# Moving the feed-forward's scale arithmetic and one query cast from VectorE to GpSimd

## What was changed

VectorE no longer makes the three small operations of the row's quantising step: it signals as soon as the largest magnitude is there, and GpSimd makes four in their place (the factor, the clipped maximum, its reciprocal by a power of -1, and the product). Part 1 of the split queries is cast on GpSimd, between the other parts. In the prologue of the second attention the sum of the next tile's rows stands behind the root and the queries of the tile ahead, and no longer in front of them.

```diff
@@ -85,7 +85,7 @@
         CO = sb("CO", [128, C_END])
         identf = CO[:, C_ID:C_ID + 128]
         identb = sb("identb", [128, 128], bf16)
-        negroot = sb("negroot", [128, 1])
+        negroot = sb("negroot", [128, 2])
         NV = sb("NV", [128, 2 * NP0 * (128 + 128)])
 
         N = NV[:, 0:2 * NP0 * 128].rearrange("p (c h n) -> p c h n", c=2, h=NP0)
@@ -206,7 +206,7 @@
         TG = wide[:, D:D + F1]
         HG = wide[:, D + F1:D + F1 + 2 * FT * 128].rearrange("p (u n) -> p u n", u=2)
         XQT = sb("XQT", [128, 2, 2, 128], bf16)
-        xscale = sb("xscale", [128, 2, 4])
+        xscale = sb("xscale", [128, 2, 5])
         hscale = sb("hscale", [128, 2, 3])
         HQT = sb("HQT", [128, FT, 128], bf16)
 
@@ -888,7 +888,8 @@
             ch = Chain(dve, dve_own)
             link = ch.link
 
-            nc.vector.memset(negroot[:, :], -0.5).then_inc(setup_done, 1)
+            nc.vector.memset(negroot[:, 1:2], -1.0)
+            nc.vector.memset(negroot[:, 0:1], -0.5).then_inc(setup_done, 1)
             nc.vector.memset(ones[:, :], 1.0)
             nc.vector.memset(magic[:, 0:1], MAGIC)
             nc.vector.memset(magic[:, 1:2], -MAGIC)
@@ -1225,9 +1226,6 @@
                     maxima1(b + 2, u, 0)
                 if rows:
                     spread(b + 1, v)
-                if query:
-                    dve.wait_ge(xr_ready, b + 4)
-                    nc.vector.tensor_copy(q6[:, :, :, 1, :], heads(xq[:, 1, :])).then_inc(xm_ready, 1)
 
             for b in range(-3, 2):
                 attend1(b, b % 2)
@@ -1271,30 +1269,20 @@
                 if rows:
                     dve.wait_ge(rstd_ready, 2 * B + 3 + b)
                     dve.wait_ge(centred, b + 3)
-                    top0 = mark(nc.vector.tensor_reduce(xs[:, 0:1], XF[:, u, :], AX.X, ALU.max,
-                                                        apply_absolute_value=True))
+                    nc.vector.tensor_reduce(xs[:, 0:1], XF[:, u, :], AX.X, ALU.max,
+                                            apply_absolute_value=True).then_inc(xmax_ready, 1)
                 if cur:
                     reach(top1)
 
                     dve.wait_ge(xfactor_ready, b + 1)
                     top1 = mark(nc.vector.tensor_scalar(hs[:, 0:1], hs[:, 0:1], xs[:, 3:4], EPS, ALU.mult, ALU.max))
-                if rows:
-                    reach(top0)
-                    top0 = mark(nc.vector.tensor_scalar(xs[:, 0:1], xs[:, 0:1], rstd[:, u, :], EPS, ALU.mult, ALU.max))
                 if cur:
                     reach(top1)
                     inv1 = mark(nc.vector.reciprocal(hs[:, 1:2], hs[:, 0:1]))
-                if rows:
-                    reach(top0)
-                    nc.vector.reciprocal(xs[:, 1:2], xs[:, 0:1]).then_inc(xmax_ready, 1)
                 if cur:
                     reach(inv1)
                     nc.vector.tensor_scalar(hs[:, 1:2], hs[:, 1:2], xs[:, 3:4], 127.0, ALU.mult,
                                             ALU.mult).then_inc(hscale_ready, 1)
-                if rows:
-                    dve.wait_ge(xmax_ready, b + 3)
-                    nc.vector.tensor_scalar(xs[:, 1:2], xs[:, 1:2], rstd[:, u, :], 127.0, ALU.mult,
-                                            ALU.mult).then_inc(xstep_ready, 1)
                 if more:
                     var = mark(nc.vector.bn_stats(st[:, 1 - u, :], X[:, b + 3, :]))
                 if more:
@@ -1320,7 +1308,7 @@
             for b in range(-1, 2):
                 feed(b, b % 2)
             with dve.Fori(1, B // 2 - 2) as i:
-                ch.enter(i - 1, 14)
+                ch.enter(i - 1, 10)
                 for u in range(2):
                     feed(i * 2 + u, u)
                 ch.leave(B // 2 - 3)
@@ -1614,7 +1602,7 @@
             def root(b, u):
 
                 pool.wait_ge(var_ready, b + 1)
-                nc.gpsimd.tensor_tensor(rstd[:, u, :], veps[:, u, :], negroot[:, :], ALU.pow).then_inc(rstd_ready, 1)
+                nc.gpsimd.tensor_tensor(rstd[:, u, :], veps[:, u, :], negroot[:, 0:1], ALU.pow).then_inc(rstd_ready, 1)
 
             def keys(b, u):
 
@@ -1640,7 +1628,7 @@
                 added, first, key, cur, placing = turn_has(b, -2, 3, 2, 0, -3)
                 if added:
                     pool.wait_ge(var2_ready, b - 1)
-                    nc.gpsimd.tensor_tensor(rstd[:, 2, :], veps[:, 2, :], negroot[:, :],
+                    nc.gpsimd.tensor_tensor(rstd[:, 2, :], veps[:, 2, :], negroot[:, 0:1],
                                             ALU.pow).then_inc(rstd2_ready, 1)
                 if placing:
                     scatter(b - 3, s, 0)
@@ -1712,6 +1700,7 @@
                     nc.gpsimd.tensor_copy(Q6[:, u, :, :, t, :], heads(xq[:, 0, :])).then_inc(q6_ready, 1)
                 pool.wait_ge(xr_ready, b + 1)
                 hold(pool)
+                nc.gpsimd.tensor_copy(Q6[:, u, :, :, 1, :], heads(xq[:, 1, :])).then_inc(xm_ready, 1)
                 nc.gpsimd.tensor_copy(Q6[:, u, :, :, 4, :], heads(xq[:, 1, :])).then_inc(q6_ready, 1)
                 pool.wait_ge(xm_ready, b + 1)
                 hold(pool)
@@ -1734,9 +1723,9 @@
             values1(0, 0)
             total(0, 0)
             for b in range(3):
-                total(b + 1, (b + 1) % 2)
                 root(b + B, b % 2)
                 queries1(b, b % 2)
+                total(b + 1, (b + 1) % 2)
             total(4, 0)
             for b in range(2):
                 attend1(b, b % 2)
@@ -1758,6 +1747,11 @@
                     nc.gpsimd.tensor_tensor(hs[:, 2:3], hs[:, 0:1], wdeq[:, 2:3], ALU.mult).then_inc(hfactor_ready, 1)
                 if rows:
                     pool.wait_ge(xmax_ready, b + 3)
+                    hold(pool)
+                    nc.gpsimd.tensor_scalar(xs[:, 1:2], rstd[:, u, :], 127.0, None, ALU.mult)
+                    ch.link(nc.gpsimd.tensor_scalar(xs[:, 0:1], xs[:, 0:1], rstd[:, u, :], EPS, ALU.mult, ALU.max))
+                    ch.link(nc.gpsimd.tensor_tensor(xs[:, 4:5], xs[:, 0:1], negroot[:, 1:2], ALU.pow))
+                    nc.gpsimd.tensor_tensor(xs[:, 1:2], xs[:, 1:2], xs[:, 4:5], ALU.mult).then_inc(xstep_ready, 1)
                     nc.gpsimd.tensor_tensor(xs[:, 2:4], xs[:, 0:1].to_broadcast([128, 2]), wdeq[:, 0:2],
                                             ALU.mult).then_inc(xfactor_ready, 1)
                     pool.wait_ge(xstep_ready, b + 3)
@@ -1778,8 +1772,10 @@
             for b in range(-1, 2):
                 feed(b, b % 2)
             with pool.Fori(1, B // 2 - 2) as i:
+                ch.enter(i - 1, 4)
                 for u in range(2):
                     feed(i * 2 + u, u)
+                ch.leave(B // 2 - 3)
             for b in range(B - 4, B):
                 feed(b, b % 2)
```

## The program it belongs to

```python
def _L1_xattn_ref(q, k, v):            # q: layernorm(x), k = v = ctx
    H, KV = (32, 8); D = E // H; G = H // KV
    scores = jnp.einsum('bkgsd,bktd->bkgst', qh, kh) / scale
    weights = jax.nn.softmax(scores, axis=-1)
    out = jnp.einsum('bkgst,bktd->bkgsd', weights, vh)
...
def act_quant(x):
    scale = 127.0 / jnp.clip(jnp.max(jnp.abs(x), axis=-1, keepdims=True), EPS, None)
    return jnp.clip(jnp.round(x * scale), -128.0, 127.0) / scale
def bitlinear(x, w):
    return jnp.einsum('bsd,od->bso', act_quant(x), weight_quant(w))
gate = jax.nn.silu(bitlinear(x, w_gate))
up = bitlinear(x, w_up)
return bitlinear(gate * up, w_down)    # x: layernorm(x), 256 -> 832 -> 256
```

## Baseline

| | |
|---|---|
| median of 3 runs | 711.9 us (710.0 to 714.21) |
| profiled execution, its own time | 714.18 us |
| its span | 712.4 us |
| busy over the span: PE, DVE, ACT, POOL | 77%, 66%, 57%, 48% |
| 500 to 600 us (second attention), busy: PE, DVE, ACT, POOL | 88.91, 95.08, 85.02, 55.71 us |
| 640 to 700 us (feed-forward), busy: PE, DVE, ACT, POOL | 51.46, 56.49, 49.73, 26.37 us |

### One profiled run, no edit

How to read it: one execution, slowest core, us unless ns; L and a number is a source line. 1 busy time by engine, 2 the same in 40 slices (tenths; PEclk the granted TensorE clock), 3 DMA queues, 4 the chain that set the end, 5 groups by cost and what they waited for, 6 DMA issues and landing times.

```text
span 712.4 us, 14215 instructions
## 1 busy us (share of the span) xinstructions
PE 550.9 (77%) x4162; PEld 385.4 (54%) x4162; DVE 466.7 (66%) x1380; ACT 405.0 (57%) x1092; POOL 344.3 (48%) x462
## 2 busy tenths in 40 slices
PE   5967889899999999655077767128889989878886
PEld 4857777677777777435043334014445555425554
DVE  1244477767777778653034355338999999859995
ACT  1244775886666666234123233016888888867886
POOL 3410126666566666567024366565565553234441
PEclk9996999999999999896579899657999999998999
DMA  9769962211000000037999956543222200000001
GB/s 335 288 212 202 311 219 83 81 57 40 29 27 18 10 13 11 9 100 200 280 289 303 257 103 107 95 148 101 82 83 73 77 25 23 1 1 16 33 34 37
DMA packets 57712, 78.56 MB, mean 110 GB/s; under 512 B 10851, under 2 KB 45181, under 8 KB 57536
## 3 DMA queue, kind: packets, MB, share of 16 engines
q1 hardware_dynamic: 46912, 68.44, 32.3%
q0 software_dynamic: 10752, 9.51, 6.8%
HBM read 49.27 MB, written 44.38 MB: 131 GB/s over the span
## 4 chain that ended last, share of the span: by engine, by line
issue 33%; POOL 19%; DMA 15%; DVE 15%; PE 13%; ACT 4%; DVEq 1%; POOLq 1%; SPq 0%; ACTq 0%
POOL sent L1633 13%; DMA summed<-OS,SI 13%; DVE nm L1142 3%; PE PS L505 2%; POOL rstd L1617 2%; PE PS L454 1%; ACT P L1394 1%; PE PS L435 1%; POOL X L1705 1%; DMA FAB<-fold 1%; DVE RD L1150 1%; PE PS L740 1%; PE PS L722 1%; PE PS L837 1%; PE PS L443 1%
## 5 line engine op out<-in xcount | busy, mean ns | idle before, releaser
L1633 POOL DMA_INDIRECT sent<-XR,where x128 | 135.2, 1056 | 39.9 <-issue 39.3
L1394 ACT ACTIVATE P<-PS,nmx 128x128 f32<-128x128 f32 x256 | 91.1, 382 | 18.0 <-DVE nmx L950 18.0
L1679 POOL DMA_INDIRECT summed<-OS,SI x32 | 49.9, 1560 | 72.6 <-issue 31.7
L1515 ACT ACTIVATE P<-PS 128x512 f32<-128x512 f32 x128 | 72.6, 598 | 12.5 <-PE PS L740 10.8
L1142 DVE TENSOR_REDUCE nm<-PS 128x8 f32<-128x1024 f32 x64 | 77.7, 1214 | 1.1 <-PE PS L722 0.7
L505 PE MATMUL PS<-xnT,NV 128*128 128x128 f32 x512 | 65.9, 292 | 8.4 <-ACT xnT L1381 8.4
L505 PEld LDWEIGHTS PS<-xnT,NV 128*128 128x128 f32 x512 | 64.7, 207 | 10.5 <-ACT xnT L1381 8.8
L556 PE MATMUL PS<-NV,MID 128*128 128x256 f32 x256 | 61.4, 384 | 0.0
L1394 ACT ACTIVATION_READ_ACCUMULATOR P<-PS,nmx 128x1 f32 x256 | 56.4, 220 | 0.0
L1617 POOL TENSOR_TENSOR rstd<-veps,negroot 128x1 f32<-128x1 f32 x48 | 27.6, 576 | 53.8 <-DVE veps L925 48.1
L740 PE MATMUL PS<-WOW 120*128 120x512 bf16 x128 | 47.2, 392 | 5.3 <-ACT P L1515 2.8
(11 more groups left out here) (230 smaller groups left out, 1285.2 us busy)
## 6 DMA issues: line engine op xcount, KB each, us to landing
NV<-summed SPq DMA_DIRECT2D x32, 256.0 KB, 3.0
sent<-XG SPq DMA_DIRECT2D x1, 5136.0 KB, 31.7
XG<-sent SPq DMA_DIRECT2D x32, 160.5 KB, 5.3
summed<-YS SPq DMA_DIRECT2D x1, 4224.0 KB, 31.3
WOW<-wgu SPq DMA_DIRECT2D x10, 384.0 KB, 4.6
turned<-KKA SPq DMA_DIRECT2D x16, 192.0 KB, 3.4
WOW<-turned SPq DMA_DIRECT2D x16, 192.0 KB, 2.4
WOW<-fold SPq DMA_DIRECT2D x3, 992.0 KB, 15.5
```

Of the source, the lines that this page charges most:

```text
L1394: ins = nc.scalar.activation(P[:, u, h, :], bank[h // 4][:, (h % 4) * 128:(h % 4) * 128 + 128], ACT.Exp, bias=nmx[:, u, h:h + 1], accum_ou ...
L1515: nc.scalar.activation(PE1[:, kv, :], bank[4 + kv % 2], ACT.Exp, scale=SCALE1).then_inc(e_ready, 1)
L1633: nc.gpsimd.indirect_dma_start(sent, bass.IndirectOffsetOnAxis(ap=where[:, r, k:k + 1], axis=0), XR[:, r, :], None, bounds_check=E * CAP - ...
L1679: nc.gpsimd.indirect_dma_start(summed[j % 2], bass.IndirectOffsetOnAxis(ap=SI[:, j:j + 1], axis=0), OS[:, j % RING, :], None, bounds_check ...
```

## Expected

VectorE was taken as the busiest engine in both stages, with another chain almost level in each. From 711.9 us: -0.5 (second attention), +2.0 (its prologue), +0.3 (feed-forward's beginning) = 713.7 us, range 709.5 to 718.0 us.

## On the chip

Run time went up by 1.9%.

| | before | after |
|---|---|---|
| median | 710.95 us (709.85 to 714.21, 4 runs) | 724.37 us (720.14 to 726.9, 4 runs) |
| ratio, 95% interval | | 1.0192 (1.0148 to 1.0235) |
| profiled execution: its time, span | 714.18, 712.4 us | 726.9, 725.1 us |
| DVE busy, POOL busy | 466.7, 344.3 us | 460.5, 370.7 us |

What follows compares the result with a forecast made beforehand.

Steps and rivals of the forecast that it cites:

- the failed step: Feed-forward turns: GpSimd's added power and three operations, an estimated 1.2 us, use up the centring's 1.09 us slack; zero over 14 turns.
- The gain of 0.12 us a turn on VectorE: Feed-forward: three small operations leave VectorE, two of which only filled latency, so a turn of 4.25 us loses about 0.12 us.
- The stage's beginning: Where the feed-forward begins: +0.3 us, counted once.
- the rounded row's late arrival at TensorE: Feed-forward: the rounded row reaches TensorE's transposes, ahead of the hidden row's, 1.2 us later; zero over 14 turns.
- The prologue: Second attention's prologue: tile 2's sum comes about 1.7 us later on GpSimd; +2.0 us, once.
- the pile of sums ahead of the root of tile 3: Second attention's prologue: sums of tiles 3, 4 and 5 pile up ahead of that root; no separate size within +2.0 us.
- The cast: Second attention: the 0.30 us leaving VectorE mostly become a wait on TensorE; -0.5 us over 13 turns instead of -3.9.
- The opposite case: Both stages: scores move up 0.25 us in 13 turns, feed-forward keeps 0.12 us in 14; less the prologue's 2 us, 709 us.

## Looking back

### Why the prediction was wrong

**The main cause.** The change made the kernel 13.4 us slower, 710.95 to 724.37 us, because GpSimd's arithmetic for the row's quantising step made a loop through GpSimd and VectorE longer than the turn. In each feed-forward turn GpSimd started only when the hidden row's step was there, made four new operations, rounded, took the root and centred the next row; VectorE's maximum of that row waited for the centring, and the next hidden row's step stands behind that maximum. The loop is 4.71 us long, and a turn had been 4.25 us. With this arithmetic alone put back on VectorE the kernel took 714.06 us: 10.3 us of the loss. With the same GpSimd work started earlier, at the row's maximum, the turn was 4.25 us again and the stage 7.4 us shorter, so the place of the added chain in the turn, and not GpSimd's load by itself, is the cause. TensorE's granted clock was 2.4 GHz from 660 to 700 us both before and after, and has no part in the longer turn.

**The feed-forward: the failed step.** The forecast saw this chain and its slack of 1.09 us, estimated the added operations at 1.2 us, called the slack used up, and counted zero over 14 turns. Its own two numbers already leave 0.1 us a turn uncovered, which it put at nothing without a reason. The added chain measured 1.71 us. In the kernel before, GpSimd's turn began so:

```profile
660.46 0.19 POOL L1758 TENSOR_TENSOR hscale<-hscale,wdeq 128x1 f32<-128x1 f32 x1 [2.09 <-DVE hscale L1292]
660.60 0.19 POOL L1761 TENSOR_TENSOR xscale<-xscale,wdeq 128x2 f32<-128x2 f32 x1
660.77 0.48 POOL L1765 TENSOR_SCALAR YS<-YS,xscale 128x256 f32<-128x256 f32 x1
```

From GpSimd's first operation of a turn to the start of the rounding it was 660.77 - 660.46 = 0.31 us before and 659.62 - 657.60 = 2.02 us after. The power took 0.57 us against the estimate's 0.55 us, but the two `TENSOR_SCALAR` operations took 0.23 and 0.29 us rather than 0.2, and each hand-over by a semaphore added about 0.08 us. With 1.2 us the loop would have been 4.71 - 0.51 = 4.20 us, and zero would have been about right for the steady turns; 0.5 us too little in a loop passed 13 or 14 times is 6 to 7 us. The mis-sized term is this one. The rest of the stage's 10.4 us lies at its two ends, told below. The gain of 0.12 us a turn on VectorE was overruled by it and never seen.

**The stage's beginning.** The forecast gave +0.3 us; from the attention's last but one addition to the first product it took 12.03 us against 10.57 us, so +1.5 us. One such chain now stands on GpSimd ahead of the last addition, which came 7.16 us behind the one before it instead of 6.28 us; the other 0.6 us lie between it and the first product.

**A second loop behind the first.** The forecast named the rounded row's late arrival at TensorE and priced it at nothing. It was paid at the end of the stage: the last two turns took 4.61 and 4.79 us instead of 3.28 and 3.85 us, 2.3 us in all, and VectorE's last product waited 1.75 us for ScalarE's gate, which stands behind that row. With the centring cut to 32 columns, the maximum's wait vanished and the turn still took 4.53 us, held, as its waits say, by TensorE, ScalarE and VectorE's product over two turns. So in the steady turns it would have cost 0.28 us each by itself; that kernel ran once.

**The prologue.** The forecast said that tile 2's sum would come 1.7 us late (its own two times give 1.8 us) and counted +2.0 us once. VectorE did wait 1.85 us there, but the loss to the root of tile 4 was 4.2 us. With the old order of the sums put back it fell by 3.6 us and the time to 719.54 us. The forecast named the pile of sums ahead of the root of tile 3 and gave it no price. What it missed: the load of tile 5 is issued only after tile 3 is summed, and GpSimd waited 2.58 us for it. That wait is real but mostly hidden: with the sum of tile 5 moved behind the root of tile 3, the root of tile 4 gained only 1.0 us. How the other 2.6 us split between the late sum of tile 2, GpSimd's serial work and TensorE's clock (granted at 0.74 of 2.4 GHz from 480 to 500 us before and at 0.65 after, where the engine was busy for 13.4 us instead of 16.1 us) was not separated.

**The cast.** The forecast said that most of the 0.30 us would turn into a wait on TensorE, and in eight of the turns it did: VectorE waits 0.31 to 0.40 us for the scores there. In the first three turns it did not, and there lie 0.8 us of the gain. The forecast gave -0.5 us for the 13 turns; they became 1.2 us shorter. With the cast alone moved the kernel took 710.39 us against 710.41 us, since the prologue became about 1.0 us longer and gave the gain back. The forecast had no term for that. GpSimd no longer waits 2.13 us for VectorE's cast, so that its next addition runs beside VectorE's two copies, which end 1.1 us later; that this is the 1.0 us was not tested by itself.

**The opposite case.** The way to 709 us that the forecast kept open needed VectorE to be the limit of both stages. It was at 94% busy time in the feed-forward and still not the only limit: the chain through GpSimd was within 1.1 us of it. The attention's turns became 0.1 us shorter in the mean, not 0.25 us.

### What to carry to other kernels

Work that moves to an idle engine is free only as long as the chain that it joins has slack in every turn: measure that slack at the reader (here 1.09 us between centring and maximum), and price the new chain from start to start, with hand-overs, not by summed durations. Ask too what the engine that takes the work no longer waits for, and what its next operation will then meet. In a loop, any overrun is paid in each turn, and where the sum comes out level with the slack the honest forecast is a cost, not zero. If the work must move, start its chain at the earliest input and put what waits for something later behind it: that alone gave 7.4 us of 10.4 us back in this stage, with 0.03 us of slack left between centring and maximum.

### What the runs showed of the hardware

- GpSimd's operations on one element a partition differ: 0.19 us for a product of two tensors, 0.23 and 0.29 us for `TENSOR_SCALAR` with one and two steps, 0.57 us for a power. The Trainium skill, "GPSIMD Engine Reference", section "2.1 Instruction dispatch", says that each instruction is dispatched by resident software on the engine's cores; the traces agree in so far as a one-element operation is never under 0.19 us.
- A copy of 24x512 bf16 on VectorE took 1.35 us instead of 0.29 us when it began 0.06 us after the start of a GpSimd addition of 1.26 us. Changed kernel, DVE, then POOL:

```profile
487.97 1.35 DVE L1160 COPY WOW<-WOW 24x512 bf16<-24x512 bf16 x1 [0.17 <-ACT WOW L1493]
489.24 0.42 DVE L1161 COPY WOW<-WOW 24x1024 bf16<-24x1024 bf16 x1
...
487.91 1.26 POOL L1679 TENSOR_TENSOR NV<-NV 128x512 f32<-128x512 f32 x1
489.24 1.00 POOL L1680 TENSOR_TENSOR X<-NV 128x256 f32<-128x256 f32 x1
```

  GpSimd's next addition, which began with VectorE's next copy, took 1.00 us instead of 0.73 us. The same two times came with the cast alone on GpSimd and with the quantising step put back. With the old order of the sums the first copy began 0.07 us ahead of the addition and kept its 0.29 us, and the second one, of 24x1024, took 1.48 us instead of 0.42 us. DVE, then POOL of that kernel:

```profile
486.05 0.29 DVE L1160 COPY WOW<-WOW 24x512 bf16<-24x512 bf16 x1
486.26 1.48 DVE L1161 COPY WOW<-WOW 24x1024 bf16<-24x1024 bf16 x1
...
486.12 1.33 POOL L1679 TENSOR_TENSOR NV<-NV 128x512 f32<-128x512 f32 x1
```

  So the old order does not remove the meeting, and with the cast alone, under that same order, it was the first copy that was hit: 0.06 us behind the addition's start or 0.07 us ahead of it decide which one it is. Without the cast on GpSimd, in the kernel before, both copies ran undisturbed. The Trainium skill, "SBUF — State Buffer", section "Terms", says that VectorE and GpSimd share a pair of ports, held for a whole instruction, and that the loser "fully blocks". The first copy's end at 489.32 us, 0.15 us after the addition's end, agrees; in the kernel with tile 5's sum moved another copy, of 0.54 us, also ended 0.15 us after an addition did (494.13 and 493.98 us).
